# Writing out the loops over output tiles in the last stage of an attention and expert layer

**Profiler page.** One profiled execution on the slowest core, in us unless ns is written; L12 is line 12 of the kernel. 1 busy time (PEld: TensorE's weight loads), 2 busy tenths in 40 slices (PEclk: granted clock), 3 DMA queues, 4 the chain that ended last, 5 costly groups with the idle time before them and its releaser, 6 DMA issues.

```text
span 1628.3 us, 44346 instructions
## 1 busy us (share of the span) xinstructions
PE 1516.4 (93%) x12544; PEld 809.4 (50%) x12545; DVE 1151.6 (71%) x2501; ACT 900.6 (55%) x1628; POOL 578.6 (36%) x780
## 2 busy tenths in 40 slices
PE   5799959999999999999999999999999999999688
PEld 2788824444444444444444444444444355555233
DVE  5799887777777777777778777777777244444267
ACT  1677726566666666666666666666666533333000
POOL 1444402445444432232223222322232443332653
PEclk8799969999999999999999999999999999999889
DMA  6488851322232223222322232223222367555787
GB/s 159 152 264 266 237 151 26 84 73 68 61 92 76 67 64 93 75 69 65 92 70 69 68 97 68 64 74 91 69 63 70 107 199 228 179 179 149 240 289 258
DMA packets 161453, 198.02 MB, mean 122 GB/s; under 512 B 45792, under 2 KB 95072, under 8 KB 161024
## 3 DMA queue, kind: packets, MB, share of 16 engines
q1 hardware_dynamic: 124224, 114.99, 24.0%
q10 hardware_dynamic: 24192, 46.72, 10.0%
q0 software_dynamic: 12992, 35.77, 7.4%
HBM read 109.13 MB, written 63.12 MB: 106 GB/s over the span
## 4 chain that ended last, share of the span: by engine, by line
PE 79%; DVE 10%; issue 5%; DMA 2%; ACT 2%; SPq 1%; POOL 1%; DVEq 0%; ACTq 0%; POOLq 0%
PE PS L1275 28%; PE PS L1330 28%; PE PS L1371 11%; PE PS L1395 6%; DVE pm L1082 5%; PE PS L1353 2%; DVE mx L1087 1%; PE PS L1221 1%; PE PS L1227 1%; ACT arena L772 1%; DVE arena L963 1%; PE PS L1256 1%; DVE mx L1086 1%; PE PS L1260 0%; PE PS L1192 0%
## 5 line engine op out<-in xcount | busy, mean ns | idle before, releaser
L1082 DVE TENSOR_REDUCE pm<-PS 128x1 f32<-128x512 f32 (+3 forms) x1280 | 715.7, 602 | 210.4 <-PE PS L1275 195.7
L846 ACT ACTIVATE arena<-PS 128x512 f32<-128x512 f32 (+1 forms) x1152 | 613.1, 574 | 285.3 <-PE PS L1275 263.2
L1275 PE MATMUL PS<-arena 97*64 97x512 f16 (+7 forms) x5120 | 695.4, 353 | 39.6 <-DVE pm L1082 20.9
L1330 PE MATMUL PS<-arena 128*33 128x512 f32 (+3 forms) x2560 | 635.3, 532 | 1.9 <-POOL arena L625 1.9
L1275 PEld LDWEIGHTS PS<-arena 96*64 96x64 f16 (+1 forms) x5120 | 328.6, 110 | 431.8 <-DVE pm L1082 143.9
L625 POOL TENSOR_SCALAR_AFFINE_SELECT arena<-arena 128x256 f32<-128x256 f32 (+1 forms) x256 | 110.6, 432 | 562.0 <-ACT arena L846 562.0
L1330 PEld LDWEIGHTS PS<-arena 128*33 128x33 f32 x2560 | 159.1, 111 | 82.1 <-POOL arena L625 3.0
L1371 PE MATMUL PS<-w_hi,arena 128*128 x576 | 171.3, 379 | 1.4 <-ACT arena L865 0.7
L865 ACT ACTIVATE arena<-PS 128x1024 f16<-128x1024 f32 x72 | 73.7, 1024 | 141.7 <-PE PS L1353 139.7
L1275 PE MATMUL PS<-later,deny 128*64 128x128 f16 x1024 | 145.3, 222 | 0.0
L1133 DVE SCALAR_TENSOR_TENSOR arena<-PS,eb_bc 128x512 f32<-128x512 f32 x72 | 49.8, 692 | 113.0 <-PE PS L1371 109.2
(11 more groups left out here) (172 smaller groups left out, 1305.4 us busy)
## 6 DMA issues: line engine op xcount, KB each, us to landing
expert_rows<-arena SPq DMA_DIRECT2D x72, 256.0 KB
comb_hl<-arena SPq DMA_DIRECT2D x256, 64.0 KB
arena<-q_pieces ACTq DMA_DIRECT2D x96, 128.0 KB
arena<-k_pieces ACTq DMA_DIRECT2D x96, 128.0 KB
v_rows<-arena SPq DMA_DIRECT2D x8, 1056.0 KB, 7.2
arena<-v_rows ACTq DMA_DIRECT2D x32, 264.0 KB
arena<-in_x SPq DMA_DIRECT2D x16, 512.0 KB, 5.8
xn_rows<-arena SPq DMA_DIRECT2D x16, 512.0 KB, 6.0
```

What stands on the lines that cost most here:

```text
L846: a.activation(probs[kk % 4][:, a_ * CH:a_ * CH + w], PS[:, s2_bank(k, x), 0:w], ACT.Exp, scale=SCALE).then_inc(s["exp_done"], 1)
L1082: v.reduce_max(pm[:, c, r, p:p + 1], PS[:, S1_BANK[n], 0:w], AX).then_inc(s["s1_done"], 1)
L1275: last = t.matmul(PS[h:h + P // 2, bank, cols], lhsT[:, h:h + P // 2], rhs, start=start, stop=stop)
L1330: last = t.matmul(PS[rows_, 6 + c % 2, CH - wds[a]:CH], v_sb[pu % 2][:, j + a, :], probs[pk % 4][:, a * off:a * off + wds[a]], start=p_ in ...
```

**Timings so far.**

| what | us |
|---|---|
| median of 3 executions | 1629.86 |
| lowest, highest | 1628.45, 1630.55 |
| the profiled execution, its own time | 1630.04 |
| span of its trace | 1628.3 |
| TensorE matmul busy | 1516.4 (93%) |
| VectorE busy | 1151.6 (71%) |
| ScalarE busy | 900.6 (55%) |
| GpSimd busy | 578.6 (36%) |

**Reference program.**

```python
x = L0_attn_x                                    # 2 x 2048 x 512, f32
xn = _layernorm(x, axis=-1)
# attention: 16 heads of 32, latent of 128, causal; out = o @ Wo.T + bo
# experts: 8, the two with the highest gate logits are averaged after relu
x = x + attn(xn, Wq, Wdkv, Wuk, Wuv, ln_g, ln_b, Wo_h, Wo, bo) \
      + ffn(xn, gate_w, gate_b, expert_w, expert_b)
```

**Modification.** The three loops of the last stage are Python loops now, so that the code of every tile is written out with constant offsets and constant semaphore counts. In the kernel before, the engine itself counts `m` in a register. The order of the work on each engine, the tiles, the buffers and the waits are the same.

```diff
@@ sync: stores and residual loads @@
             with sp.Fori(BESIDE + 5 + OUT_RING, PT // 2) as i:
                 expert_rows(i)
-            with sp.Fori(0, NT // OUT_RING - 1) as m:
+            for m in range(NT // OUT_RING - 1):
                 for q in range(OUT_RING):
                     result(m, q)
                     residual(m + 1, q)
@@ vector: sums @@
-            with dve.Fori(0, NT // OUT_RING) as m:
+            for m in range(NT // OUT_RING):
                 for q in range(OUT_RING):
                     sums(m, q)
@@ tensor: projection @@
             for q in range(OUT_RING):
                 project(0, q, False)
-            with pe.Fori(1, NT // OUT_RING) as m:
+            for m in range(1, NT // OUT_RING):
                 for q in range(OUT_RING):
                     project(m, q, True)
```

**Outcome.** The kernel needs nearly the same time, 0.28% less.

| what | before | after |
|---|---|---|
| median of 16 executions, us | 1628.55 | 1624.1 |
| lowest, highest, us | 1624.3, 1633.15 | 1620.38, 1627.08 |
| ratio after to before | | 0.9972, 95% interval 0.9962 to 0.9981 |
| span of the profiled execution, us | 1628.3 | 1623.0 |

The kernel is 4.45 us faster. The profiled execution after took 1624.85 us. Single executions of either kernel differ by up to 9 us, so one trace is no measure of a gain of 4 us; the traces show where time goes, and the ratios of many executions what an edit is worth. The last stage began at 1508.10 us in the trace before and at 1506.59 in the one after, so 1.5 of the 5.3 us between the two spans lie ahead of the changed code. Of the executions of the kernel before that the experiments use, one took 1794.52 us at a granted clock of 0.84, where the others had 0.97, and the ratios leave it out.

What follows compares the result with a forecast made beforehand. The prediction took TensorE's matmul chain to bound the last stage, with transfers as a floor; a third of its 22.6 us of issue waits, 7.5 us, counted as saved, giving 1622 us, between 1604 and 1640.

Steps and rivals of the forecast that it cites:

- bound by TensorE: Last stage: TensorE's 384 projection matmuls need 83.6 us at 0.218 us each; the stage takes 115.4 us, 31.9 us lost.
- the register work costs nothing where issue is quick: TensorE's projection loop: 81 matmuls took 19.17 us, 0.237 us each, so the change can only save where issue is slow.
- the long stretch in which TensorE issues slowly: Last stage: 12 matmuls in 21 us, 18.4 us over their pace, beginning before TensorE's loop in code already written out.
- A third of TensorE's 22.6 us of waits on issue: Last stage: the share of TensorE's issue waits counted as saved, 7.5 us, hence 1622 us.
- The sum: Last stage: saving of 7.5 us from removing loop-counter arithmetic, branches and run-time offsets on TensorE, VectorE and SyncE.
- The floor that transfers set: Last stage: DMA engines 0.98 busy at 336 GB/s just after the slow stretch, so not all that is saved can be kept.
- The strongest other way: Three newly written-out groups: first-run code issues slowly under dense transfers, one more stretch giving 1648 us; slower by over 0.2%: 0.26.

**Why the forecast had the right direction and 1.7 times the size.**

**The main cause.** The kernel went from 1628.55 to 1624.1 us, ratio 0.9972 (0.9962 to 0.9981), mainly because in the last stage, the 32 output tiles, TensorE's queue lost 192 register instructions that worked out the offsets of its weight loads. Leaving out these alone, with all loops kept, gave 0.9982 (0.9973 to 0.9991); writing TensorE's loop out but still working the offsets out in registers gave 1.0001 (0.9990 to 1.0012). Writing out TensorE's loop alone gave 0.9979 (0.9965 to 0.9993), SyncE's alone 0.9995 (0.9984 to 1.0006), VectorE's alone 1.0003 (0.9992 to 1.0014). So about 3 of the 4.45 us are shown for the offsets (1.5 to 4.4 by the interval); the remaining 1.5 us lie within the intervals and aren't assigned. At which places in the stage the offsets cost this time no trace shows.

**What held.** The forecast read the last stage as bound by TensorE, at 0.218 us for each of 384 matmuls when nothing disturbs it, with about 32 us lost. With the gathers of the stage left out the 384 took 83.05 us, and the span fell by 31.1 us, 28.6 of them in the last stage. That is one execution, and far clear of the 9 us by which executions differ. It said that the register work costs nothing where issue is quick. At a clock of 1.00 the kernel before ran 30 matmuls in the 6 us from 1590 to 1596 and the kernel after 29, so in such places the register work is hidden. It said that the long stretch in which TensorE issues slowly, 12 matmuls in 21 us, begins in code that was written out already, so that the change could not take it away: it stayed, and lasted 26 us instead of 22. The reason given was luck, though. With loops on TensorE, 96 matmuls come ahead of the loop, and in the three other traces with that loop, with VectorE alone written out, with SyncE alone and with constant offsets, the stretch began in the loop, after 100 to 105 matmuls; it stayed in all of them.

**The step that failed is the size.** A third of TensorE's 22.6 us of waits on issue was counted as saved, 7.5 us, to make 1622 us. The measured saving was 4.45 us, and the waits fell by 4.9 us in the traces, to 17.7. The third was a guess; no row stood behind it, and that it came within a factor of two was luck. Nor do the waits on issue of single traces measure the gain: they were 18.2 us with SyncE's loop alone written out, which gained nothing that could be measured (0.9995), and 21.6 us with the loops kept and TensorE's offsets constant, which did gain (0.9982). A count was possible in the trace before: outside the long stretch only two short ones lay in the looped code, 4.6 and 3.5 us long, and they and the end of the long one hold about nine of the 192 offset instructions. If each cost a step of 0.70 us, in which instructions come there, that would be about 6 us. This is an estimate from the trace, over the 4.45 us measured, and no row bears it out: in the long stretch before, the last matmuls ahead of the loop came as slowly as those in it, about 2.1 us apart both times. These are rows of its chain of waits; the loop's matmuls begin at 1544.01:

```profile
1533.37 0.59 PE PS L1395
...
1535.53 0.58 PE PS L1395
...
1544.01 0.59 PE PS L1395
...
1546.11 0.59 PE PS L1395
```

**The sum also counted three engines, and three kinds of work, as one.** It named the loop's arithmetic, the branches and the run-time offsets of TensorE, VectorE and SyncE. Only TensorE's offsets are shown to have cost anything: with its loop and branch gone and the offsets kept in registers the ratio was 1.0001. On SyncE it was plain to see, a store issued 7 us after its tile's last sum, 0.1 us after it when written out, and with that alone the ratio was 0.9995. The store was late, and having it on time brought nothing that could be measured.

**The floor that transfers set is neither shown nor ruled out.** The forecast said that transfers would take back part of what is saved. VectorE's waits for gathered rows did rise, from 6.2 to 11.1 us, but they were 5.9 us with TensorE's loop alone written out, which gained about as much.

**The strongest other way fell.** It was that code run for the first time issues slowly while transfers are dense, one more such stretch making 1648 us. The changed kernel runs all 32 tiles on TensorE as new code, where the kernel before ran 16 (the first eight, and the first pass of the loop), and in the 30 us from 1587 to 1617 it ran 137 matmuls of it with 29.5 us busy, at a DMA share of 0.80. Issue was slow in old code, too: the two short stretches of the kernel before, from 1579 and from 1600 us, lie in the second and third pass of its loop, after 227 and 299 matmuls. The Trainium skill, page "Runtime: NRT & Kernel Launch", section "Instruction fetch mechanics", says that the sequencer fetches the next block of code by a DMA queue of its own while it runs the current one, mostly hidden. The traces agree: from 1508 us to the end of the span there are five instruction packets after and three before, and none falls into a slow stretch. The same section says that a taken branch to code outside the fetched window stalls, and names this as a reason to write loops out. Here the branch was not the cost: with the branch kept and the offsets gone the gain was there (0.9982).

**What stays open.** Why TensorE and VectorE issue in steps of 0.70 us in these stretches was not found. Shown is that they are absent without the gathers, and that in both kernels the long one ends 3 to 4 us after the end of the last gather that GpSimd issues before a pause of about 7 us (1545.6 and 1548.9 us before, 1554.0 and 1558.1 after). Gathers by themselves are not enough: after the change TensorE ran freely from 1558 to 1584 us while GpSimd issued them. How an offset instruction comes to cost time, and where, is open as well.

**What to carry to other kernels.**

A run-time offset in a matmul's operand puts a register instruction into TensorE's own queue. Where the queue ran freely here it hid behind the matmuls (30 and 29 matmuls in 6 us); that it costs where issue is slow is what remains, and is argued, not seen in a trace. Constant offsets are what was worth having here, with or without the loop. An engine's loop is best written out alone first: two of three loops here brought nothing that could be measured, VectorE's among them, though after the change the end of the chain lies on VectorE. And where an engine idles on "issue", ask first what else runs in that stretch: here about 28 us of the last stage hung on the gathers, and 4.45 us on the loops.

**What the hardware showed that was not expected.**

In a stretch of over 20 us, which did not come without the gathers, TensorE's instructions came 0.70, 1.40 or 2.10 us apart, and VectorE stood for 8 to 14 us at a time (14.2 us before, 8.0 and 10.5 after); GpSimd kept its own pace of 1.25 us a gather. Neither the DMA share nor the gathering alone makes it: after the change TensorE ran freely from 1572 to 1580 us at a share of 1.04, with a gather about every 1.25 us.

```profile
1572.00:1576.00 4.00, 4.00 (x20) 1.83 (x19) 2.94 (x5) 0.00 (x0) 3.09 (x4) 1.00 1.04 410
1576.00:1580.00 4.00, 4.00 (x21) 1.81 (x19) 1.77 (x3) 0.00 (x0) 3.09 (x4) 1.00 1.04 411
```

The slow stretch costs once more behind its end, since the clock has fallen while TensorE was mostly idle. The granted clock was 0.50, the lower level of 1.2 GHz, from 1536 us to the end of the stretch, and still so in the 4 us after it, when the queue ran again and only 10 matmuls were done, where the 4 us from 1572 us, at a clock of 1.00, hold 20:

```profile
1554.00:1558.00 4.00, 1.17 (x2) 0.21 (x2) 0.00 (x0) 0.00 (x0) 0.04 (x1) 0.50 0.39 125
1558.00:1562.00 4.00, 3.94 (x10) 1.47 (x10) 3.64 (x6) 0.00 (x0) 1.06 (x2) 0.50 0.21 70
```
